# Order and layouts of the preparation in a four-layer kernel: mixed 1x1 weights first, adapter by chunks, adapter stores by block rows

## What was changed

The mixed 1x1 weights are computed right after the condition network. Their source lies in a tile of its own, a quarter of the columns on each quarter of the partitions, so four products of 8 rows each fill one bank; all results are staged in `bout`, and four stores follow, behind the taps and the first samples on SyncE. VectorE waits for these stores (`gst`) before it copies the second adapter into `bout`. The small loads go first, the 1x1 weights next, the adapters behind them. `loraA` is laid out on the host so that the 128 weights of a chunk are adjacent, and `aout` so that what one block of samples needs is one row of 4 KB on each partition.

```diff
-        aout = at.sb("aout", [P, KC, B, 2 * R])
+        aout = at.sb("aout", [P, B, KC, 2 * R])
-        wk = [loraA[0:NE, i, :] for i in range(2)]
-        aggst = [loraA[:, 2 + i, 0:BANK] for i in range(2)]
+        wk = at.sb("wk", [P, PIECES, BANK])          # WKG = P // N; PIECES = C * C // (WKG * BANK)
...
@@ sync
+            for dst, src in small:
+                sp.dma_start(dst, src).then_inc(small_in, 16)
             sp.dma_start(gcol[:, :], a["gate_rows"]).then_inc(gate_in, 16)
+            for g in range(WKG):
+                sp.dma_start(wk[g * N:g * N + NE, :, :], a["wk"][:, g * PIECES * BANK:(g + 1) * PIECES * BANK]
+                             .rearrange("e (t c) -> e t c", c=BANK)).then_inc(wk_in, 16)
             for j in range(NJ):
                 sp.dma_start(loraA[:, j, :], a["loraA"][:, j * L:(j + 1) * L]).then_inc(la_in, 16)
-            for dst, src in small:
-                sp.dma_start(dst, src).then_inc(small_in, 16)
-            sp.dma_start(ash[:, :, :].rearrange("p (c q) r -> p c q r", q=QC),
-                         a["laS"].rearrange("(c m q) r -> m c q r", m=P, q=QC)).then_inc(ash_in, 16)
+            sp.dma_start(ash[:, :, :], a["laS"].rearrange("p (k r) -> p k r", r=R)).then_inc(ash_in, 16)
...
-            sp.wait_ge(fa_mm, KC)
-            for t in range(2):
-                sp.dma_start(wk[t], a["wk"][:, t * PIECE:(t + 1) * PIECE]).then_inc(wk_in[t], 16)
+            sp.wait_ge(ag_ok, PIECES)
+            for g in range(WKG):
+                sp.dma_start(scr["agg"][:, g * PIECES * BANK:(g + 1) * PIECES * BANK],
+                             bout[g * N:(g + 1) * N, :, :].rearrange("n t c -> n (t c)")).then_inc(gst, 16)
+            sp.wait_ge(soft, 8)
+            sp.dma_start(scr["aggb"], aggb[:, :]).then_inc(stored, 16)
             sp.wait_ge(fa_ok, KC)
             sp.wait_ge(shared_ok, B)
             for b in range(B):
-                sp.dma_start(scr["la"][b], aout[:, :, b, :]).then_inc(stored, 16)
-            sp.wait_ge(soft, 9)
-            sp.dma_start(scr["aggb"], aggb[:, :]).then_inc(stored, 16)
+                sp.dma_start(scr["la"][b], aout[:, b, :, :]).then_inc(stored, 16)
...
-            for t in range(C * C // PIECE):
-                sp.wait_ge(ag_ok, t + 1)
-                for g in range(P // N):
-                    sp.dma_start(scr["agg"][:, t * PIECE + g * BANK:t * PIECE + (g + 1) * BANK],
-                                 aggst[t % 2][g * N:(g + 1) * N, :]).then_inc(gst[t % 2], 16)
-                if t + 2 < C * C // PIECE:
-                    sp.dma_start(wk[t % 2], a["wk"][:, (t + 2) * PIECE:(t + 3) * PIECE]).then_inc(wk_in[t % 2], 16)
...
@@ tensor
-                    lhs = loraA[:, j, :].rearrange("p (c m q) -> p c q m", m=P, q=QC)[:, mc, q, :]
-                    mm = pe.matmul(ps[4 + kc % 2][:, j * B * RI:(j + 1) * B * RI], lhs, G[:, :], start=True, stop=True)
+                    mm = pe.matmul(ps[4 + kc % 2][:, j * B * RI:(j + 1) * B * RI], loraA[:, j, kc * P:(kc + 1) * P],
+                                   G[:, :], start=True, stop=True)
...
+            pe.wait_ge(soft, 7)                      # behind the condition network, ahead of the adapters
+            for g in range(WKG):
+                mm = pe.matmul(ps[0][g * N:g * N + NE, 0:N], att[:, :], ident[0:N, 0:N], start=True, stop=True)
+            mm.then_inc(att_mm, 1)
+            pe.wait_ge(att_ok, WKG)
+            pe.matmul(ps[1][0:N, 0:C], attT[0:NE, :], bias_k[:, :], start=True, stop=True).then_inc(mlp_mm, 1)
+            pe.wait_ge(wk_in, 16 * WKG)
+            pe.wait_ge(crow_ok, 1)
+            for t in range(PIECES):
+                if t >= 2:
+                    pe.wait_ge(ag_ok, t - 1)
+                for g in range(WKG):
+                    mm = pe.matmul(ps[2 + t % 2][g * N:(g + 1) * N, :], attT[g * N:g * N + NE, :],
+                                   wk[g * N:g * N + NE, t, :], start=True, stop=True)
+                mm.then_inc(ag_mm, 1)
...
@@ vector
+            for t in range(PIECES):
+                dve.wait_ge(ag_mm, t + 1)
+                dve.tensor_copy(bout[:, t, :], ps[2 + t % 2][:, :]).then_inc(ag_ok, 1)
...
-                dve.tensor_copy(aout[:, kc, :, 0:R].rearrange("p b (i j) -> p b i j", j=NJ),
+                dve.tensor_copy(aout[:, :, kc, 0:R].rearrange("p b (i j) -> p b i j", j=NJ),
                                 ps[4 + kc % 2][:, 0:B * R].rearrange("p (j b i) -> p b i j", j=NJ, i=RI)).then_inc(fa_ok, 1)
+            dve.wait_ge(gst, 16 * WKG)
             for t in range(8):
                 dve.wait_ge(fb_mm, t + 1)
                 dve.tensor_copy(bout[:, t, :], ps[6 + t % 2][:, :]).then_inc(fb_ok, 1)
```

More of the change, by code:

```diff
@@ L79, in prologue @@
 def prologue(nc, ps, a, scr, taps, xb, crow_row):
-    PIECE = 4 * BANK
+    WKG = P // N
+    PIECES = C * C // (WKG * BANK)
     with ExitStack() as ctx:
@@ L121, in prologue @@
         att = at.sb("att", [N, NE])
-        attT = at.sb("attT", [NE, N])
+        attT = at.sb("attT", [P, N])
         aggb = at.sb("aggb", [N, C])
@@ L129, in prologue @@
             at.sem(s) for s in ("small_in", "gate_in", "la_in", "lb_in", "av_in", "ash_in", "rk_in"))
-        wk_in = [at.sem(f"wk_in{i}") for i in range(2)]
+        wk_in, att_mm, att_ok = at.sem("wk_in"), at.sem("att_mm"), at.sem("att_ok")
         zeroed, taps_in, taps_ok = at.sem("zeroed"), at.sem("taps_in"), at.sem("taps_ok")
@@ L141, in prologue @@
         bst = at.sem("bst")
-        gst = [at.sem(f"gst{i}") for i in range(2)]
+        gst = at.sem("gst")
         block = ctx.enter_context(nc.Block())
@@ L188, in _ @@
             sp.dma_start(scr["vp"], vpo).then_inc(stored, 16)
-            for t in range(C * C // PIECE):
-                sp.wait_ge(ag_ok, t + 1)
-                for g in range(P // N):
-                    sp.dma_start(scr["agg"][:, t * PIECE + g * BANK:t * PIECE + (g + 1) * BANK],
-                                 aggst[t % 2][g * N:(g + 1) * N, :]).then_inc(gst[t % 2], 16)
-                if t + 2 < C * C // PIECE:
-                    sp.dma_start(wk[t % 2], a["wk"][:, (t + 2) * PIECE:(t + 3) * PIECE]).then_inc(wk_in[t % 2], 16)
             sp.wait_ge(stored, 16 * (B + 4))
             sp.wait_ge(taps_in, 16 * TAPS * PH)
+            sp.wait_ge(gst, 16 * WKG)
             sp.wait_ge(bst, 32 * 2)
@@ L202, in _ @@
                 sp.wait_ge(crow_in[i], 16)
-                sp.wait_ge(gst[i], 64 * (P // N))
         @block.gpsimd
@@ L234, in lora_a @@
                     pe.wait_ge(fa_ok, kc - 1)
-                mc, q = divmod(kc, QC)
                 for j in range(NJ):
-                    lhs = loraA[:, j, :].rearrange("p (c m q) -> p c q m", m=P, q=QC)[:, mc, q, :]
-                    mm = pe.matmul(ps[4 + kc % 2][:, j * B * RI:(j + 1) * B * RI], lhs, G[:, :], start=True, stop=True)
+                    mm = pe.matmul(ps[4 + kc % 2][:, j * B * RI:(j + 1) * B * RI], loraA[:, j, kc * P:(kc + 1) * P],
+                                   G[:, :], start=True, stop=True)
                 mm.then_inc(fa_mm, 1)
@@ L262, in _ @@
                 mm.then_inc(fb_mm, 1)
[L264 to L267, removed]
             pe.wait_ge(rk_in, 32)
@@ L277, in _ @@
             mm.then_inc(vp_mm, 1)
[L278 to L285, removed]
         @block.vector
@@ L317, in _ @@
             dve.tensor_scalar(att[:, :], ex[:, :], rs[:, 0:1], None, ALU.mult).then_inc(soft, 2)
+            dve.wait_ge(att_mm, 1)
+            for g in range(WKG):
+                rows = slice(g * N, g * N + NE)
+                dve.tensor_copy(attT[rows, :], ps[0][rows, 0:N]).then_inc(att_ok, 1)
+            dve.wait_ge(mlp_mm, 4)
+            dve.tensor_copy(aggb[:, :], ps[1][0:N, 0:C]).then_inc(soft, 1)
+            for t in range(PIECES):
+                dve.wait_ge(ag_mm, t + 1)
+                dve.tensor_copy(bout[:, t, :], ps[2 + t % 2][:, :]).then_inc(ag_ok, 1)
             dve.wait_ge(ash_in, 16)
             for b in range(B):
-                dve.tensor_copy(aout[:, :, b, R:2 * R], ash[:, :, :]).then_inc(shared_ok, 1)
+                dve.tensor_copy(aout[:, b, :, R:2 * R], ash[:, :, :]).then_inc(shared_ok, 1)
             for kc in range(KC):
                 dve.wait_ge(fa_mm, kc + 1)
-                dve.tensor_copy(aout[:, kc, :, 0:R].rearrange("p b (i j) -> p b i j", j=NJ),
+                dve.tensor_copy(aout[:, :, kc, 0:R].rearrange("p b (i j) -> p b i j", j=NJ),
                                 ps[4 + kc % 2][:, 0:B * R].rearrange("p (j b i) -> p b i j", j=NJ, i=RI)).then_inc(fa_ok, 1)
+            dve.wait_ge(gst, 16 * WKG)
             for t in range(8):
@@ L328, in _ @@
                 dve.tensor_copy(bout[:, t, :], ps[6 + t % 2][:, :]).then_inc(fb_ok, 1)
[L329 to L332, removed]
             dve.wait_ge(rk_mm, 1)
@@ L344, in _ @@
                                      op0=ALU.mult, op1=ALU.add).then_inc(taps_ok, 1)
[L345 to L349, removed]
     return at.sem_range()
@@ L1584 @@
```

(4 more changed lines are left out.)

## What the kernel has to compute

```python
# x: (32, 128, 2048)
x = x + ffn0(conv(x, cond_128))             # grouped 9-tap convolution + context row; 2048x2048 product + adapters
x = x + ffn1(cond1x1(x, cond_128))          # 1x1 convolution with mixed weights; routed memory
# adapters of ffn0 (8 blocks of samples, 16 adapters of rank 32):
A_eff = einsum('bn,nri->bri', gate, lora_A);  B_eff = einsum('bn,nor->bor', gate, lora_B)
# mixed 1x1 weights (32 samples, 8 kernels of 128x128):
att   = softmax(gelu(gelu(c @ W0 + b0) @ W1 + b1) @ W2 + b2)
agg_w = einsum('bk,koi->boi', att, weight[..., 0]);  agg_b = att @ bias_k
# memory of ffn1: rk = aux_keys @ Wr.T;  value products aux_values @ Wvd.T
```

## Where the time went without the edit

| what | value |
|---|---|
| median of 3 runs | 2807.2 us (2803.81 to 2807.64) |
| profiled execution: own time, span | 2803.76 us, 2802.1 us |
| mean granted TensorE clock | 0.98 |
| TensorE busy in the span | 2686.1 us (96%) |
| VectorE busy | 1394.6 us (50%) |
| granted clock, 0 to 70, 70 to 105, 105 to 140 us | 1.00, 0.69, 0.58 |
| DMA share in the same order (0 to 35, 35 to 70, 70 to 105, 105 to 140 us) | 0.92, 0.49, 0.92, 0.40 |

### One profiled run, no edit

How to read it: one execution, slowest core, us unless ns; L and a number is a source line. 1 busy time by engine, 2 the same in 40 slices (tenths; PEclk the granted TensorE clock), 3 DMA queues, 4 the chain that set the end, 5 groups by cost and what they waited for, 6 DMA issues and landing times. The chain is left out here.

```text
span 2802.1 us, 40193 instructions
## 1 busy us (share of the span) xinstructions
PE 2686.1 (96%) x14797; PEld 2296.7 (82%) x14797; DVE 1394.6 (50%) x2525; ACT 675.7 (24%) x1187; POOL 281.8 (10%) x256
## 2 busy tenths in 40 slices
PE   7499889899999999999999999999997999999998
PEld 5299889788888888887788888888886999999997
DVE  2277667333343434344534333434336767676766
ACT  0000000122221222123222122212224434444443
POOL 0165455100000000001000000000001000000000
PEclk9699999999999999999999999999998999999999
DMA  7666565333333332335433333233335344444443
GB/s 243 165 220 236 204 233 190 126 118 113 119 115 111 125 125 106 119 113 206 144 117 118 111 125 125 105 118 114 120 136 189 135 165 150 165 150 156 158 145 125
DMA packets 148063, 410.18 MB, mean 146 GB/s; under 512 B 45400, under 2 KB 68704, under 8 KB 122320
## 3 DMA queue, kind: packets, MB, share of 16 engines
q1 hardware_dynamic: 102032, 201.46, 21.8%
q10 hardware_dynamic: 30528, 137.38, 12.1%
q0 software_dynamic: 15424, 70.22, 7.5%
HBM read 264.95 MB, written 144.05 MB: 146 GB/s over the span
## 5 line engine op out<-in xcount | busy, mean ns | idle before, releaser
L1003 PE MATMUL bank<-khi,proj_chi 128*128 128x512 f32 x2048 | 812.3, 397 | 13.7 <-DVE proj_clo L822 13.7
L1003 PE MATMUL bank<-klo,proj_chi 128*128 128x512 f32 x2048 | 806.0, 394 | 0.0
L1003 PE MATMUL bank<-khi,proj_clo 128*128 128x512 f32 x2048 | 646.5, 397 | 0.0
L822 DVE TENSOR_TENSOR proj_clo<-raw,proj_chi 128x512 fp32r<-128x512 f32 x256 | 176.3, 689 | 604.3 <-ACT proj_chi L806 602.6
L1003 PEld LDWEIGHTS bank<-khi,proj_chi 128*128 128x128 f32 x2048 | 385.3, 188 | 105.3 <-issue 13.8
L1003 PEld LDWEIGHTS bank<-klo,proj_chi 128*128 128x128 f32 x2048 | 385.5, 188 | 95.2
L1003 PEld LDWEIGHTS bank<-khi,proj_clo 128*128 128x128 f32 x2048 | 385.0, 188 | 94.4
L806 ACT ACTIVATE proj_chi<-raw 128x512 fp32r<-128x512 f32 x256 | 161.3, 632 | 1088.4 <-PE bank L1003 759.8
L453 PE MATMUL bank<-taps,conv_e 128*128 128x128 f32 x2048 | 253.5, 283 | 22.9 <-issue 14.7
L453 PEld LDWEIGHTS bank<-taps,conv_e 128*128 128x128 f32 x2048 | 240.3, 196 | 36.4 <-issue 27.2
L1169 PE MATMUL bank<-wh,zh 128*128 128x288 f32 x1024 | 227.7, 304 | 0.6 <-DVE zl L1364 0.6
(11 more groups left out here) (196 smaller groups left out, 2936.0 us busy)
## 6 DMA issues: line engine op xcount, KB each, us to landing
raw<-scr_ct SPq DMA_DIRECT2D x64, 1024.0 KB, 5.0
xb<-in_xph SPq DMA_DIRECT2D x32, 1024.0 KB, 8.1
scr_ct<-conv_ct ACTq DMA_DIRECT2D x32, 1024.0 KB, 5.3
proj_yo<-in_x SPq DMA_DIRECT2D x64, 512.0 KB, 3.5
scr_z<-proj_zo ACTq DMA_DIRECT2D x64, 512.0 KB, 2.7
scr_yz<-proj_yo ACTq DMA_DIRECT2D x64, 512.0 KB, 2.6
raw<-scr_z SPq DMA_DIRECT2D x32, 1024.0 KB, 4.9
att_yz<-scr_yz POOLq DMA_DIRECT2D x32, 1024.0 KB, 5.1
```

The lines of the kernel that those rows point to most:

```text
L822: dve.tensor_tensor(clo[:, s, :], craw[u % 2][:, s, :], chi[:, s, :].bitcast(F32), ALU.subtract).then_inc(c_lo, 1)
L1003: mm = pe.matmul(out[h][:, :], lhs[:, kc, :], rhs[:, kc, h * BANK:(h + 1) * BANK], start=(kc == 0 and lhs is chi and rhs is khi), stop=(kc ...
```

## A guess before measuring

The prologue was taken to bound the gain, through SyncE's one-order issue and last stores: convolution start 125.64 to 121 us saves 4.5 us, TensorE's clock about 2 us, so 2807.2 - 6.5, near 2800.5 us, range 2793 to 2809.

## On the chip

The edit saved 0.99% of the run time.

The changed kernel took 2778.47 us (2777.03 to 2779.63) where the kernel before, timed beside it, took 2806.75 us: a ratio of 0.9901, with a 95% interval of 0.9884 to 0.9918. That is 28 us faster.

The account below looks back on a forecast made before the run.

Parts of the forecast that it names:

- the sum's last line: Whole kernel: convolution start 4.5 us earlier, about 2 us more from TensorE arriving from work; 2807.2 - 6.5, near 2800.5 us.
- The prologue's end: Start of the convolution's first operation, forecast at 121 us instead of 125.64 us.
- The chain: Prologue: taps issued near 76 us, mixed-weight stores landed at 92 us, then second adapter, value products, copy and store: 121 us.
- The adapter's stores: Prologue, SyncE: eight gathered-adapter stores, 22.19 us in short rows, should issue in some 4 us as whole rows.
- The adapter's 128 products: Prologue, TensorE: 31.2 us with strided weights should fall to about 14.6 us with adjacent ones, but buy nothing.
- A warmer TensorE: Convolution's start: TensorE coming from work instead of idling should return about 2 us more.
- the opposite fear: Prologue: stores land 8 us later, last two product groups cost 6 us more at lower clock; near 2815 us; slower 0.12.

## Looking back

### Why the prediction was wrong

The main cause of the outcome is the place of the convolution's loop in TensorE's instruction stream, which moved by nine instructions because the prologue's TensorE program got longer. Before, the loop's two jumps back stopped TensorE for 14.7 us in all, while it waited for nothing but its own issue; in the changed kernel they don't stop it. The kernel before with nothing but three superfluous products ahead of the loop (12 instructions more) lost the stops and fell from 2806.76 to 2786.14 us, and the changed kernel with three TensorE instructions fewer ahead of the loop had them again and rose from 2778.47 to 2802.64 us. Of the 28 us, about 20.6 us are this, and the 7.7 us between 2786.14 and 2778.47 us are the rest, the reworked prologue. That the stops are fetches of instructions fits the instruction queue, which moved 58 packets in each kernel with stops and 40 in each without; what makes the fetch needed was not tried.

- **The step that failed** was the sum's last line, 2807.2 us minus 6.5 us (2800.7 us, put at 2800.5). It took the stages behind the prologue as unchanged but for 2 us of clock and gave no reason for that. The convolution went from 397.1 to 377.7 us, 19.4 us. The profile before had the sign: the convolution's products showed 14.7 us of idle time that ended with "issue", in four waits, two at each jump back of an otherwise dense loop. In this kernel that idle time depends on where the code lies, and the change moved the code.
- **The prologue's end** was forecast at 121 us and came at 118.88 us. The chain was the right one: tap issue to 76 us (73.2 measured), stores of the mixed weights landed at 92 us (VectorE went on at 91.3 us), then the second adapter, the value products and their store. One more link ends together with that store: VectorE's four operations on the taps stand behind its copy of the value products and end at 118.33 us, no earlier than the store (issued at 116.10 us, waited for during 1.4 us more), so a faster store alone would have gained next to nothing.
- **The adapter's stores** were put at about 4 us of SyncE in whole rows, a figure for which no row was named, and took 11.6 us; with short rows in the changed kernel they took 37.3 us, and the convolution began 2.9 us later. They were mis-sized, but in the changed kernel their issue ends at 90 us, ahead of the store at 116.10 us.
- **The adapter's 128 products** were to fall from 31.2 to 14.6 us with adjacent weights and took 27.8 us. The price came from the value products, which ran at TensorE's upper clock level, while the adapter's ran at the lower one, as the durations told in the last section say; that this is the whole reason is likely and was not tried. It cost nothing, as was said: TensorE waited 28.9 us behind them for the staging tile.
- **A warmer TensorE** was to return 2 us at the convolution's start. The convolution took 378.1 us behind the old prologue (with the loop moved) and 377.7 us behind the new one: 0.4 us. Of the opposite fear, the last two groups of products 6 us dearer at the lower clock after a long wait, 1.7 us came true: the second adapter's took 11.1 us instead of 9.4 us (granted clock 0.50 from 92.0 to 96.5 us), the value products 14.6 us as before.
- **The range** of 2793 to 2809 us would have held a kernel with the prologue's 7.7 us alone (2799 us), and it holds the changed kernel with the stops put back (2802.64 us). It had no room for an effect outside the prologue.

### What to carry to other kernels

Idle time of an engine that waits for its own issue, at the jumps back of a loop that is dense otherwise, can be a question of where its instructions lie, as it was here: look for it there, compare the instruction queue's packets, and try a few superfluous instructions ahead of the loop before the loop itself is tuned. When a change adds or removes instructions ahead of a long loop, time the stages one by one, or part of the gain or loss will be credited to the wrong edit. Here the place of the loop was worth nearly three times the whole reworked prologue.

### What the runs showed of the hardware

- A loop of 1,605 TensorE instructions ran its jumps back without a stop when its head lay 1 or 4 instructions behind the boundary that the traces place at instruction 2,253, and stopped TensorE for 7.3 to 8.6 us at each of two jumps when its head lay 2, 4 or 8 instructions ahead of it. With the stops the queue moved 18 packets more, nine for each jump on average, of 16.4 KB each (0.95 MB in 58). The Trainium skill, "Runtime: NRT & Kernel Launch", section "Instruction fetch mechanics", says that TensorE's instruction memory holds 2,048 instructions, is refilled in blocks of 256, and that a taken branch whose target isn't held waits for a fetch. By these figures of the Trainium skill the loop would touch 7 or 8 blocks by where it begins, of 8 that fit, an estimate; the packet size and the stops agree. The two-page window of which the same section of the Trainium skill speaks doesn't fit: a window of two such blocks could not hold this loop, and it ran without a stop. What pushes the first block out when the loop touches eight was not tried.
- The stops cost more than themselves: before, 14.7 us of idle time went with 19.4 us of the convolution, the granted clock being 0.83 in the 30 us around the first stop against 1.00 without one, and the same products taking 5.0 us more in all (253.5 against 248.5 us).
- The granted clock reads 1.00 in the first 35 us of both kernels (and from 0 to 70 us in the table of the profile before), but the durations of the first stretch are those of the lower level, 1.2 GHz. One entry of the mixed weights' products took 1,056 ns at 18 to 32 us in the changed kernel. The same entry of the kernel before took 1,056 ns at 102 to 122 us, with a granted clock of 0.50, and 597 ns at 79 to 83 us, with a granted clock of 1.00. The level rose later: the second adapter's entries took 1,075 ns up to 55.5 us and 622 ns from 56.2 us on in the kernel before, and still 1,080 ns up to 62.4 us in the changed kernel. A reading of 1.00 ahead of the first change of the clock is therefore no proof of full speed in these traces. The first adapter's products (31.2 and 27.8 us) lie in that stretch in both kernels.
